# Output rows of an adjacency kernel stored in two parts around the last group's loads

**Profile.** How to read it: one execution, slowest core, us unless ns; L and a number is a source line. 1 busy time by engine, 2 the same in 40 slices (tenths; PEclk the granted TensorE clock), 3 DMA queues, 4 the chain that set the end, 5 groups by cost and what they waited for, 6 DMA issues and landing times.

```text
span 641.1 us, 6455 instructions
## 1 busy us (share of the span) xinstructions
PE 509.9 (80%) x2949; PEld 222.1 (35%) x2949; DVE 47.1 (7%) x80; ACT 12.9 (2%) x32; POOL 0.7 (0%) x7
## 2 busy tenths in 40 slices
PE   0778888878697878797788888796979788878896
PEld 0233334323233323242333343232424234333335
DVE  3000002000003000030000030000300000300004
ACT  0000000000000000000000000000000000000000
POOL 0000000000000000000000000000000000000000
PEclk9989889889999988998898898999998889898999
DMA  9999999999999999999999999999999999999996
GB/s 363 435 440 437 415 435 440 435 416 437 442 432 419 437 439 435 414 442 439 430 419 442 439 428 421 442 439 423 426 442 437 426 426 442 436 423 427 424 421 261
DMA packets 10967, 272.81 MB, mean 426 GB/s; under 512 B 1616, under 2 KB 2000, under 8 KB 3024
## 3 DMA queue, kind: packets, MB, share of 16 engines
q1 hardware_dynamic: 10656, 272.63, 99.1%
q10 hardware_dynamic: 304, 0.07, 0.0%
HBM read 270.60 MB, written 2.10 MB: 425 GB/s over the span
## 4 chain that ended last, share of the span: by engine, by line
DMA 77%; PE 20%; SPq 2%; issue 0%; DVE 0%; ACT 0%; DVEq 0%
DMA ring<-adj_main_dram 62%; PE bank L188 19%; DMA ring<-adj_mid_dram 11%; DMA ring<-adj_last_dram 4%; SPq L151 1%; PE bank L226 1%; PE bank L199 0%; SPq L128 0%; SPq L132 0%; PE bank L234 0%; ACT aggT L257 0%; SPq L123 0%; SPq L122 0%; DVE res L324 0%; ACT std_last L252 0%
## 5 line engine op out<-in xcount | busy, mean ns | idle before, releaser
L188 PE MATMUL bank<-ring,x_sb 128*64 128x384 f32 x2688 | 484.6, 521 | 112.2 <-DMA ring<-adj_main_dram 99.8
L188 PEld LDWEIGHTS bank<-ring,x_sb 128*64 128x64 f32 x2688 | 199.2, 146 | 393.8 <-issue 248.2
L309 DVE SCALAR_TENSOR_TENSOR y<-bank,w_sb 128x192 f32<-128x192 f32 x21 | 7.5, 358 | 571.7 <-PE bank L199 571.7
L257 ACT COPY aggT<-bank 128x384 f32<-128x384 f32 x21 | 8.7, 487 | 568.4 <-PE bank L188 568.4
L199 PE MATMUL bank<-wagg,aggT 128*128 128x64 f32 x126 | 15.5, 277 | 4.1 <-ACT aggT L257 4.1
L199 PEld LDWEIGHTS bank<-wagg,aggT 128*128 128x128 f32 x126 | 14.6, 192 | 8.8 <-ACT aggT L257 7.5
L226 PE MATMUL bank<-ring,x_sb 128*64 128x128 f32 x124 | 7.9, 278 | 1.6 <-DMA ring<-adj_last_dram 1.5
L226 PEld LDWEIGHTS bank<-ring,x_sb 128*64 128x64 f32 x124 | 6.8, 136 | 2.6 <-DMA ring<-adj_last_dram 2.4
L172 PE MATMUL bank<-ident,x_sb 128*128 128x128 f32 x1 | 0.4, 447 | 8.9 <-DMA x_sb<-x_dram 8.9
L294 DVE TENSOR_TENSOR y<-y,res 128x576 f32<-128x576 f32 x7 | 5.3, 758 | 1.0
L296 DVE SCALAR_TENSOR_TENSOR y<-rowsum,y 128x576 f32<-128x576 f32 x7 | 5.3, 759 | 0.2
(11 more groups left out here) (22 smaller groups left out, 5.8 us busy)
## 6 DMA issues: line engine op xcount, KB each, us to landing
ring<-adj_main_dram SPq DMA_DIRECT2D x48, 4608.0 KB, 35.5
ring<-adj_mid_dram SPq DMA_DIRECT2D x6, 4608.0 KB, 34.8
ring<-adj_mid_dram SPq DMA_DIRECT2D x2, 2304.0 KB, 32.8
ring<-adj_mid_dram SPq DMA_DIRECT2D x4, 1152.0 KB, 29.5
x_sb<-x_dram SPq DMA_DIRECT2D x1, 2048.0 KB, 8.0
out_dram<-res SPq DMA_DIRECT2D x1, 1728.0 KB, 36.7
ring<-adj_last_dram SPq DMA_DIRECT2D x2, 768.0 KB, 32.5
ring<-adj_last_dram SPq DMA_DIRECT2D x1, 640.0 KB, 26.2
```

The costliest lines, as they stand in the source:

```text
L188: last = nc.tensor.matmul(acc[h * D:(h + 1) * D, b, 0:CHUNK], x_sb[:, j], ring[:, slot, at:at + CHUNK], start=j < 2, stop=j >= T - 2)
L257: nc.scalar.copy(aggT[:, b * CHUNK:(b + 1) * CHUNK], acc[:, b, 0:CHUNK]).then_inc(agg_copied, 1)
L309: last = nc.vector.scalar_tensor_tensor(out=y[:, b * PER_BANK:(b + 1) * PER_BANK], in0=rows_ps[:, b].rearrange("p (n d) -> p n d", d=D), s ...
```

**Timings so far.**

| what | value |
|---|---|
| median of three runs | 643.39 us |
| profiled execution's own time | 643.17 us |
| its span | 641.1 us |
| TensorE busy | 509.9 us (80%) |
| VectorE busy | 47.1 us (7%) |
| ScalarE busy | 12.9 us (2%) |
| moved by DMA | 272.81 MB, mean 426 GB/s |
| DMA on the chain that ended last | 77% of the span |
| TensorE on that chain | 20% of the span |

**Computes.**

```python
# x (8192, 64), adj (8192, 8192), w (8192,), W_agg (64, 64), all float32
agg = adj @ (x @ W_agg)
y   = x + w[:, None] * relu(agg) + (1.0 - w)[:, None] * x
m, v = mean(y, axis=-1, keepdims=True), var(y, axis=-1, keepdims=True)
out = (y - m) / sqrt(v + 1e-5)
```

**Change tried.** The one store of the 54 main slots becomes two. The first, of 18 slots (two groups, 576 KB), keeps the place between mid's loads and the last group's. The second, of the other 36 slots (four groups, 1152 KB), is issued behind the last group's loads and ahead of the store of mid's nine slots (288 KB). The final wait counts four stores.

```diff
+EARLY_GROUPS = 2
...
-            sp.wait_ge(out_ready, G)
-            sp.dma_start(out_rows[:, 0:MID_T0], res[:, 0:MID_T0]).then_inc(stored, 16)
+            early = EARLY_GROUPS * MAIN_SLOTS
+            sp.wait_ge(out_ready, EARLY_GROUPS)
+            sp.dma_start(out_rows[:, 0:early], res[:, 0:early]).then_inc(stored, 16)
 
             sp.wait_ge(slot_free, LAST * C - RING + 1)
             j = 0
...
                 j += n
+            sp.wait_ge(out_ready, G)
+            sp.dma_start(out_rows[:, early:MID_T0], res[:, early:MID_T0]).then_inc(stored, 16)
 
             sp.wait_ge(out_ready, LAST)
             sp.dma_start(out_rows[:, MID_T0:LAST_T0], res[:, MID_T0:LAST_T0]).then_inc(stored, 16)
...
-            act.wait_ge(stored, 3 * 16)
+            act.wait_ge(stored, 4 * 16)
```

**After the run.** Change in run time: -0.37%.

The changed kernel takes 640.76 us, the median of five runs (640.67 to 641.63), against 643.44 us for the kernel before beside it (643.38 to 643.61): 2.68 us less, ratio 0.9963 with a 95% interval of 0.9951 to 0.9974. The forecast was 641.8 us with a range of 641.3 to 642.7. The kernel is faster, as forecast, but by more than the range allowed.

What follows compares the result with a forecast made beforehand. Loads bound the kernel up to and into the last group, then TensorE: its matmuls end at 634.5 instead of 636.28 us, up to 1.7 us gained, 1.6 counted, the rest shifting as a whole. Predicted 641.8 us, range 641.3 to 642.7.

Steps and rivals of the forecast that it cites:

- What holds the loads: Queue before the last group: 1728 KB store holds it about 4.2 us; 576 KB takes about 1.4, loads land 2.8 us earlier.
- TensorE takes over as the limit: Last group: the end can't gain all 2.8 us, since TensorE becomes the limit; gain up to 1.7 us.
- The pace of the matmuls: Last group's 124 matmuls: at 62 ns each, from the final 60 in 3.74 us, they need 7.7 us, ending at 634.5.
- small leftovers: Allowance at the end of the kernel: 1.6 us counted of the up to 1.7 us gain.
- Stores behind the loads stay hidden: After the last load: moved 1152 KB and mid's 288 KB take 3.5 us, 633.2 to 636.7, before the last row's store near 637.5.
- The forecast's way to a slower kernel: Stores at the end run at half rate, land near 640.2; end about 1 us later, 644.4 us; slower by over 0.2%: 0.04.
- The rest of the path: From 636.28 us to VectorE's last instruction and its store: unchanged, shifts as a whole.

**Why the forecast had the mechanism and missed the size.**

**The main cause.** The last group's loads waited in their queue behind a store of 1728 KB. With 1152 KB of it moved behind them they come about 2.6 us sooner, and TensorE, which had waited for one load after the other until 635.19 us, with only 16 matmuls left to run, runs its 124 last matmuls without a wait: 6.92 us, where they had taken 9.08 us from first to last, and begun another 0.39 us after TensorE was free. 2.16 + 0.39 = 2.55 us of the measured 2.68. From there no load of the last group holds anything up: the end is set by the seventh group's last loads and TensorE's work behind them. With all 1728 KB moved the kernel took 640.74 us, with neither part of that store done at all 640.75, and the changed kernel 640.76. With 576 KB moved instead of 1152 the last group's loads still set the end, and it took 641.81.

**What holds the loads.** Forecast: the store occupies the queue for 4.2 us (411 GB/s), and the loads come 2.8 us earlier for 1152 KB. The load of 640 KB, the fourth of the ten, landed at 632.50 us with all 1728 KB ahead of it, at 631.17 with 1152 KB, at 606.37 + 23.5 = 629.9 with 576 KB and at 598.21 + 30.3 = 628.5 with none. So it gained 1.33, 2.6 and 4.0 us. This step was right, with 2.6 us where 2.8 were forecast. (The 411 GB/s count a KB as 1000 bytes; at 1024, as the page counts, 1728 KB in 4.2 us are 421 GB/s. Nothing else in the forecast depends on it.) The page "DMA: Bandwidth & Descriptors" of the Trainium skill, section "Queues, rings and completion order", says that on each engine descriptors are consumed in ring order; the 1.33 us agree.

**TensorE takes over as the limit.** Right, and it was the reason not to forecast the full 2.8 us. Before the change TensorE ended 9.47 us after turning back the seventh group (626.81 to 636.28 us); the work itself is 6.92.

**The pace of the matmuls. This is the step that failed.** The forecast took the final 60 matmuls, 3.74 us in one unbroken stretch, as TensorE's own pace: "62 ns each", "so all of them back to back need 7.7 us and end at 634.5". They need 6.92 us. Two things are in the 62 ns that do not belong there:

- Waiting. From start to start the 60 were (3.74 - 0.27) / 59 = 59 ns apart, but 55 ns where no load was missing. That is about 0.25 us of waiting, and 0.5 us once it is scaled up to 124 matmuls.
- The drawn end. A matmul is shown 273 ns long. That length stands once in 3.74 us, and was scaled up with the rest: about 0.3 us too much.

Together they are the 7.7 - 6.9 = 0.8 us, most of the 1.04 us between the forecast 641.8 and the measured 640.76. Another 0.1 us was taken off for "small leftovers" that no trace shows, and the last 0.1 us is not accounted for.

That the matmuls themselves were as fast before is shown by the kernel before with one more wait, which held the last group's matmuls back until nine of its ten loads had landed: once its granted clock was at 1.00 they ran 56 ns apart. That transfers beside them do not slow them is shown by the kernel without the stores of the 54 slots: 41 matmuls in 2 us with 378 GB/s beside them, 42 with nothing.

The free pace could be read before the change, and so could the part of the loads. 24 matmuls in 1.53 us directly behind a wait start 55 ns apart. And by the forecast's own 0.156 us a slot, the 56 slots behind the first load take 8.7 us from 627.2 us, until 635.9, just before TensorE's end at 636.28: so the loads were pacing it nearly to the end.

Why the stretch looked full: each matmul is shown as 273 ns long and the next starts 55 ns after it, so a wait adds idle time to the view only where it is longer than about 0.22 us, and then 0.22 us too little. TensorE was "busy" for 2.00 of 2.00 us both with 38 and with 42 matmuls running in them, at the same granted clock of 1.00. The list of waits held 1.5 us for these matmuls; the waiting that went away was 2.5. The weight loads, drawn 137 ns long, listed 2.4.

The page "TensorE: Matmul & The Clock Gate" of the Trainium skill, section "Wait — 56ns, not 53.3ns?", gives 55.8 ns from start to start for a matmul of 128 columns at full clock, and 55 to 56 as measured. The 55 ns from start to start measured here agree; the 59 of the last 60 matmuls before stood out against it.

**Stores behind the loads stay hidden.** Right. Leaving out all stores of the 54 slots changed nothing (640.75 us), and neither did putting all 1728 KB behind the loads (640.74). The forecast's way to a slower kernel, stores landing after the last row, did not come: the seventh group's store landed at 633.73 + 3.2 = 636.9 us, as against 636.7 forecast, and the last row's was issued at 637.5. The rest of the path, from the last of the 124 matmuls to the end of VectorE's last instruction, was unchanged as forecast: 2.8 us before and after.

**The profiled execution hides part of the gain.** Its span is only 1.6 us shorter than before (639.4 against 641.1), its time 641.63 us, the highest of five. In it the granted clock was at half where the seventh group's last three chunks begin, in the windows of TensorE (busy time and instructions of PE, PEld, DVE, ACT, POOL; clock; DMA share; GB/s):

```profile
601.00:603.00 2.00, 2.00 (x8) 0.71 (x6) 0.00 (x0) 0.00 (x0) 0.00 (x0) 0.50 1.00 424
603.00:605.00 2.00, 2.00 (x14) 0.90 (x12) 0.00 (x0) 0.00 (x0) 0.00 (x0) 0.96 1.04 442
```

It had 8 matmuls in two microseconds; the kernel before had 16 at a clock of 1.00 in the same window. It finished those chunks at 624.92 us instead of 623.96, and these 0.96 us went straight to the end, since no wait for loads is left behind them to absorb the delay. Taken back, they put the span at 638.5 us, beside the 638.6 to 638.7 of the three fastest runs. The kernel with all 54 main slots stored behind the loads was caught the same way (half clock from about 600.8 us, time 641.72 against its median of 640.74). The profiles of the kernel with 576 KB moved (641.78 us, its median 641.81) and of the kernel before had no such dip in that place. The kernel without the stores of the 54 slots had its highest but one profiled, 641.03 us, and there mid's last piece came about 0.5 us late instead. The executions without a trace stay unexplained.

**What to carry to other kernels.**

A stretch of matmuls with no visible gap is not proof that TensorE sets its pace. Divide the time from first start to last start by the number of steps between them, leave the drawn length of the last one out of it, and compare with a stretch whose data had surely arrived, before using it as the price of work that will no longer wait. When transfers near the end sit in one queue, what stands ahead of the last load costs its bytes at the queue's rate until the consumer becomes the limit. Here that crossing lies between 576 and 1152 KB moved, and beyond it moving more neither gains nor costs anything.

**What the runs showed of the hardware.**

In the kernel before with its last group's matmuls held back until the ninth load, TensorE idled for 9.0 us, and its granted clock was then at 0.50. It stayed there for about 5.1 us of dense matmuls (14 of them in a window of 1 us, 22 in one at full clock): the 124 took 9.45 us where they take 6.92 at full clock, 2.5 us more. The Trainium skill, "TensorE: Matmul & The Clock Gate", part 1, puts it so: "the default state is throttled, and activity releases the throttle"; this run agrees. The pace of the matmuls did not depend on the transfers beside them: 42 in 2 us at 418 GB/s as at none.
